# GpSimd's long instructions of an attention stage cut into pieces of 256 columns, and its bias addition spread over four pairs of groups

**Profile.** The page is one execution under the profiler, slowest core; times in us unless marked ns, Lnnn a source line. Parts: engine busy times, 40 slices in busy tenths (PEclk is TensorE's granted clock), DMA queues, the critical chain, the costliest instruction groups (busy, mean ns, idle before and its releaser), DMA issues.

```text
span 256.7 us, 5783 instructions; the slowest of 8 cores (254.1 to 256.7 us)
## 1 busy us (share of the span) xinstructions
PE 225.0 (88%) x2131; PEld 177.4 (69%) x2131; DVE 192.0 (75%) x620; ACT 158.3 (62%) x431; POOL 96.0 (37%) x103
## 2 busy tenths in 40 slices
PE   0595999979999999999699997199998989999795
PEld 0344687868888888888587885198565878868663
DVE  4269759997888999999998785267964799626912
ACT  3144559878888888998759962077948503553210
POOL 0121319886695739766720003200034250340400
PEclk9998899999999999999979999769999999999965
DMA  6999343036210462212000000300000000000000
GB/s 123 264 282 308 121 103 84 0 82 153 68 74 1 142 149 64 64 61 64 4 1 3 1 3 6 127 4 0 3 0 0 0 1 4 0 3 0 3 0 20
DMA packets 7875, 15.33 MB, mean 60 GB/s; under 512 B 1440, under 2 KB 4768, under 8 KB 7840
## 3 DMA queue, kind: packets, MB, share of 16 engines
q1 hardware_dynamic: 7840, 14.89, 20.8%
HBM read 14.75 MB, written 0.13 MB: 58 GB/s over the span
## 4 chain that ended last, share of the span: by engine, by line
PE 56%; DVE 20%; issue 8%; ACT 7%; DMA 3%; POOL 3%; SPq 1%; POOLq 0%; DVEq 0%
PE psT L1532 9%; PE psOK L1471 9%; PE psOK L1479 7%; PE psOK L1546 5%; PE psS L1516 4%; DMA arena<-wk 3%; PE psS L1729 3%; PE psOK L1729 2%; PE psT L1729 2%; DVE arena L1298 2%; PE psOK L1567 2%; DVE stat L913 2%; PE psS L1752 2%; PE psOK L1554 2%; DVE arena L925 2%
## 5 line engine op out<-in xcount | busy, mean ns | idle before, releaser
L722 ACT ACTIVATE arena<-arena 128x256 f32<-128x256 f32 x112 | 55.5, 502 | 0.7 <-DVE arena L1021 0.7
L1021 DVE CUSTOM_DVE_ANT_0 arena<-psS,arena 128x256 f32<-128x256 f32 x128 | 46.5, 419 | 3.8 <-issue 3.8
L524 POOL TENSOR_TENSOR cl<-arena,ch 128x1024 fp32r<-128x1024 f32 x8 | 20.8, 2599 | 40.4 <-DVE ch L967 40.4
L730 ACT COPY arena<-psT 128x512 f32<-128x512 f32 x64 | 33.8, 580 | 2.8 <-PE psT L1532 2.8
L1532 PE MATMUL psT<-cst,arena 128*128 128x128 f32 x256 | 34.2, 277 | 0.5 <-ACT arena L730 0.5
L1532 PEld LDWEIGHTS psT<-cst,arena 128*128 128x128 f32 x256 | 30.0, 142 | 3.1 <-ACT arena L730 0.8
L574 POOL TENSOR_TENSOR arena<-arena,cst 128x256 f32<-128x256 f32 x16 | 11.0, 688 | 39.1 <-DVE arena L1027 39.0
L1448 PE MATMUL psT<-cst,arena 128*128 128x128 f32 x32 | 6.5, 355 | 18.1 <-DVE arena L925 9.8
L1479 PE MATMUL psOK<-wvh,ch 128*128 128x256 f32 x64 | 20.0, 312 | 2.0 <-DVE KL L1004 2.0
L722 ACT ACTIVATION_READ_ACCUMULATOR arena<-arena 128x1 f32 x112 | 21.7, 194 | 0.0
L1546 PE MATMUL psOK<-arena 128*32 128x128 f32 x512 | 21.1, 283 | 0.0
(11 more groups left out here) (242 smaller groups left out, 569.6 us busy)
## 6 DMA issues: line engine op xcount, KB each, us to landing
arena<-ctx_tail SPq DMA_DIRECT2D x8, 512.0 KB, 4.2
win_then_head<-mask_head SPq DMA_DIRECT2D x8, 384.0 KB, 4.3
arena<-mask_tail SPq DMA_DIRECT2D x8, 256.0 KB, 6.9
X<-x SPq DMA_DIRECT2D x4, 256.0 KB, 5.5
win_then_head<-winT SPq DMA_DIRECT2D x1, 1024.0 KB, 12.4
arena<-wqkv SPq DMA_DIRECT2D x1, 768.0 KB, 5.0
late_weights<-woutT SPq DMA_DIRECT2D x1, 512.0 KB, 14.0
arena<-wq SPq DMA_DIRECT2D x1, 256.0 KB, 7.1
```

Source lines behind the costliest of these rows:

```text
L524: pool.tensor_tensor(cl[h][:, :, :], ctx_t[h], ch[h][:, :, :].bitcast(F32), ALU.subtract).then_inc(cl_ready, 1)
L722: act.activation(SM[g % 2][:, k, :], SM[g % 2][:, k, :], ACT.Exp, bias=least(g, k), scale=-1.0, accum_out=sums[:, g % 4, k:k + 1]).then_in ...
L730: act.copy(PT[g % 2][:, 2 * h:2 * h + 2].rearrange("p k t q -> p (k t q)"), psT[h][:, :]).then_inc(pt_ready, 1)
L1021: dve.tensor_tensor_reduce(SM[g % 2][:, k, :], ps_s[k][:, TAIL * (g % 2):TAIL * (g % 2) + TAIL], msk_b[s % 2][:, TAIL * j:TAIL * j + TAIL] ...
```

**Old kernel.**

| what | value |
|---|---|
| median of 3 timed runs | 258.71 us (258.65 to 258.72) |
| the profiled execution | 258.52 us, its span on the slowest core 256.7 us |
| the 8 cores' spans | 254.1 to 256.7 us, mean granted TensorE clock 0.946 to 0.960 |
| busy: PE, DVE, ACT, POOL | 225.0, 192.0, 158.3, 96.0 us |
| stretch 60 to 88 us: PE, DVE, ACT, POOL busy of 28 | 28.00, 24.80, 25.34, 18.22 us |
| stretch 123 to 129 us: PE busy of 6 | 3.96 us, clock 1.00 |
| stretch 129 to 142 us: PE busy of 13 | 12.47 us, clock 0.87 |
| POOL L524, 128x1024, float32 minus high part | 8 of mean 2599 ns |
| POOL L545, the same for the input weight, 128x1024 | 2 of mean 2374 ns |
| POOL L540, 128x256 | 12 of mean 623 ns |
| DVE L1073 (`join_head`), 8 instructions, min/median/max | 946/956/4635 ns |
| DVE L1039 (last step of `attended`), 16, min/median/max | 352/352/2240 ns |
| DVE L972 (split of a 128x512 weight), its second instruction | 0.42 us |

**Computes.**

```python
x = x + cross_attention(layernorm(x), ctx, ctx, mask, wq, bq, wk, bk, wv, bv, wo, bo)
x = x + ssm_layer(layernorm(x), ...)
x = x + guided_attention(layernorm(x), ...)

def cross_attention(query, key, value, mask, ...):
    Q, K, V = heads(query @ wq + bq), heads(key @ wk + bk), heads(value @ wv + bv)
    scores = einsum('bhqd,bhkd->bhqk', Q, K) / sqrt(16)
    scores = where(mask[:, None] == 0, -1e9, scores)      # mask 0 is left out
    return merge(einsum('bhqk,bhkd->bhqd', softmax(scores), V)) @ wo + bo
```

**Modification.** It divides the 128x1024 instructions of `context_low` into four of 256 columns (on both the two chunks and their halves), those of `split_input_weight` into two of 512 (the rounding) and four of 256 (the subtraction), and `mask_values` into four of 256; only the last piece raises the semaphore. The one addition of the bias to all eight tiles of X (128x2048, ahead of the spreading of pair 12) becomes eight of 128x256, two behind the spreading of each of the pairs 10 to 13, and VectorE waits for the tiles that it reads.

```diff
--- before.py
+++ after.py
@@ -383,6 +383,8 @@
         FLAG_AT = WO_AT = GROUPS - SB
         assert len(HEAD_AT) == MC
 
+        BIAS_AT = DUOS - 6
+
 
         WARM_2 = 14
 
@@ -521,7 +523,12 @@
             def context_low(s, h):
 
                 pool.wait_ge(ch_ready, 2 * s + h + 1)
-                pool.tensor_tensor(cl[h][:, :, :], ctx_t[h], ch[h][:, :, :].bitcast(F32), ALU.subtract).then_inc(cl_ready, 1)
+                for c in range(NC):
+                    for k in range(2):
+                        cols = slice(TAIL * k, TAIL * k + TAIL)
+                        low_part = pool.tensor_tensor(cl[h][:, c, cols], ctx_t[h][:, c, cols], ch[h][:, c, cols].bitcast(F32),
+                                                      ALU.subtract)
+                low_part.then_inc(cl_ready, 1)
 
             def pair_queries(s, c):
 
@@ -546,18 +553,29 @@
 
             def split_input_weight(c):
                 pool.wait_ge(w3_in, W3_ALL)
-                split_weight(winh[:, c, :], winl[:, c, :], win_s[:, c, :], w3_split, c)
+                for k in range(2):
+                    cols = slice(HALF * k, HALF * k + HALF)
+                    high = pool.tensor_copy(winh[:, c, cols], win_s[:, c, cols])
+                high.then_inc(w3_split, 1)
+                pool.wait_ge(w3_split, 2 * c + 1)
+                for k in range(4):
+                    cols = slice(TAIL * k, TAIL * k + TAIL)
+                    low_part = pool.tensor_tensor(winl[:, c, cols], win_s[:, c, cols], winh[:, c, cols].bitcast(F32), ALU.subtract)
+                low_part.then_inc(w3_split, 1)
 
             def mask_values(s):
 
                 pool.wait_ge(msk_in[s % 2], 32 * (s // 2 + 1))
-                pool.tensor_scalar(msk_b[s % 2], msk_b[s % 2].bitcast(I32), 0.0, BIG, ALU.is_equal, ALU.mult).then_inc(msk_ready, 1)
-
-            def add_bias():
-                pool.wait_ge(w2_in, W2_ALL)
-                pool.wait_ge(xn_ready, NT)
-                pool.tensor_tensor(X[:, :, :], X[:, :, :], bo_b[:, :].unsqueeze(1).broadcast_to([P, NT, D]),
-                                   ALU.add).then_inc(xbo_ready, 1)
+                for j in range(SB):
+                    m = msk_b[s % 2][:, TAIL * j:TAIL * j + TAIL]
+                    piece = pool.tensor_scalar(m, m.bitcast(I32), 0.0, BIG, ALU.is_equal, ALU.mult)
+                piece.then_inc(msk_ready, 1)
+
+            def add_bias(t):
+                if t == 0:
+                    pool.wait_ge(w2_in, W2_ALL)
+                    pool.wait_ge(xn_ready, NT)
+                pool.tensor_tensor(X[:, t, :], X[:, t, :], bo_b[:, :], ALU.add).then_inc(xbo_ready, 1)
 
             def small_weights():
 
@@ -595,11 +613,12 @@
                     split_input_weight(0)
                 if d == 2:
                     split_input_weight(1)
-                if d == DUOS - 4:
-                    add_bias()
                 if d == DUOS - 3:
                     small_weights()
                 spread_inverse(d)
+                if 0 <= d - BIAS_AT < NT // 2:
+                    add_bias(2 * (d - BIAS_AT))
+                    add_bias(2 * (d - BIAS_AT) + 1)
 
             def general_way():
                 enter_general(pool)
@@ -1041,13 +1060,14 @@
 
             def add_attention(s):
 
-                dve.wait_ge(xbo_ready, 1)
+                dve.wait_ge(xbo_ready, 2 * s + 2)
                 dve.wait_ge(wo_mm, s + 1)
                 dve.tensor_tensor(X1[:, 2 * s:2 * s + 2, :], X[:, 2 * s:2 * s + 2, :], ps_wo, ALU.add).then_inc(x1_ready, 1)
 
             def add_last(t):
 
                 k = t - NT + 2
+                dve.wait_ge(xbo_ready, t + 1)
                 dve.wait_ge(wo_mm, SETS + k)
                 dve.tensor_tensor(X1[:, t, :], X[:, t, :], ps_last[k], ALU.add).then_inc(x1_ready, 1)
                 dve.wait_ge(x1_ready, SETS + k)
```

**Forecast.** TensorE was taken to bound the attention stage. Gains of 3.3, 1.1 and 1.3 us made 5.7; less 0.5 to 0.9 us, net about 5.0 us faster: 253.8 us, range 251.8 to 256.2.

**Outcome.** Change in run time: -2.5%.

The changed kernel takes 252.66 us against 258.72, a ratio of 0.9754 (95% interval 0.9724 to 0.9785), so 6.4 us (5.6 to 7.1) faster. One of its four runs was disturbed (272.36 us) and is left out of the ratio, though not of the median. The profiled execution took 253.1 us, its span on the slowest core is 251.3 us, against 258.52 and 256.7.

The account below looks back on a forecast made before the run.

Parts of the forecast that it names:

- The main cause: Near 123 us, VectorE's mask-head reading could not start during GpSimd's 4.59 us bias addition: 4.63 us against a 0.96 median.
- The effect on TensorE, and its clock: Behind the mask-head reading, TensorE waits 2.04 us, then runs at a lower clock: rounds 11.05 us apart, 3.9 us lost.
- The residual wait: With pieces of 0.6 to 0.7 us, VectorE waits for one at most: 0.6 us taken off each gain.
- The start: Weight split at the start, 2.07 us against 0.42: 1.65 less 0.6, about 1.1 us gained.
- The step of the pair at 53 us: Last step of a pair, 2.24 us against 0.35: 1.9 less 0.6, about 1.3 us gained, no more than TensorE waits.
- The price: GpSimd's chain ending near 38 to 44 us: added starts and VectorE instructions slipping between pieces cost 0.5 to 0.9 us.
- the bias: Dividing the bias addition near 122 us gives back 3.9 less 0.6, so 3.3 us.
- the remainder: All beside the bias, 1.7 us: start about 1.1, step of the pair about 1.3, against 0.5 to 0.9 us back.

**Why the prediction was right, and which of its terms were too small.**

**The main cause.** The prediction said that VectorE's reading of a mask head could not start while GpSimd's 4.59 us bias addition ran. That is what cost most: with the bias alone changed the kernel took 254.3 us against 258.5, 4.0 us of the whole 6.4. What counts is how long the one GpSimd instruction is that this VectorE instruction meets, and not how much GpSimd has to do: eight pieces back to back at the same place gave nearly the same (254.8 us), and so, but for 0.8 us, did leaving the bias whole and reading the mask head one group later (255.3 us). With everything divided but the bias the lock is back, 4.59 us of GpSimd and 4.65 us of VectorE, against 0.95 us alone.

The Trainium skill has the mechanism in "SBUF — State Buffer", section "Who interferes with whom": GpSimd's only port pair is VectorE's second one, and it is "an exclusive lock"; a VectorE instruction with two SBUF inputs contends with a GpSimd instruction that reads SBUF, and so does one in a mode that uses both of VectorE's ports, where one of the two engines holds the pair for a whole instruction and "the other fully blocks". The traces agree for the bias addition: the reading, both of whose inputs are in SBUF, took 4.65 us for 0.95 us of work, and the wait was the rest of the running instruction, not a share of speed.

**The effect on TensorE, and its clock.** The prediction took the loss from two rounds of scores (TensorE's first matmuls on the scores of a pair), 11.05 us apart instead of 7.1, and so counted the pause and the lower clock behind it in one number, 3.9 us. That was right for the slowest core: the rounds are 7.20 us apart after the change, 3.85 us less, and the granted clock of 128 to 132 us went from 0.72 to 1.00. But the fall of the clock is not certain. In the kernel before it came on seven of the eight cores; on core 6 the pause was the same 2.06 us, the granted clock stayed at 1.00, and the rounds lay 9.65 us apart (timeline of core 6):

```profile
125.70 0.39 PE L1516 MATMUL psS<-KH,q_high 32*128 32x256 f32 x4
...
135.35 0.39 PE L1516 MATMUL psS<-KH,q_high 32*128 32x256 f32 x4
```

So of the 3.85 us the pause cost 2.45 and the lower clock 1.4.

**The residual wait, taken too large.** The prediction took 0.6 us off this for one piece that VectorE would still meet. VectorE did meet one (1.50 us instead of 0.95 with the pieces back to back, 0.55 us of waiting), but TensorE was busy 12.00 of the 12 us around it: there a wait of that size fits into VectorE's slack. So 4.0 us came instead of 3.3. In the changed kernel two of the eight readings on each core take 1.50 us, and no round of scores is later for it.

**The start, taken too small.** The prediction gave the split of the key weight near 12 us 1.1 us, as durations alone. On core 4 the rounding got 1.09 us shorter, but the subtraction behind it waited for the next piece and took 1.10 instead of 0.69 us, so 0.68 us remained. What was left out was TensorE. It pauses there until the normalised rows come, and behind that pause it can run at the lower clock. On core 0, timeline and stretch of the kernel before, then after:

```profile
21.94 1.97 PE L1448 MATMUL psT<-cst,arena 128*128 128x128 f32 x8 [4.25 <-DVE arena L925]
```

```profile
18.00:30.00 12.00, 8.06 (x49) 6.42 (x50) 9.27 (x35) 6.06 (x15) 2.76 (x1) 0.72 0.68 199
```

```profile
20.22 1.36 PE L1468 MATMUL psT<-cst,arena 128*128 128x128 f32 x8 [1.96 <-DVE arena L944]
```

```profile
18.00:30.00 12.00, 9.89 (x69) 6.84 (x68) 10.67 (x41) 6.18 (x15) 3.19 (x4) 1.00 0.77 245
```

The pause went from 4.25 to 1.96 us, the granted clock of the 12 us from 0.72 to 1.00, and the same eight transposes from 1.97 to 1.36 us. Five of eight cores kept full clock there after the change, none before (0.72 or 0.86). Their pauses were 1.58 to 2.28 us, those of the other three 2.26 to 4.09, so the length of the pause alone does not tell which it will be. Over the eight cores the round of scores near 36 us came 2.1 us earlier (at 34.0 instead of 36.1 us on the mean). The slowest core of the profiled execution had nothing of this: its weight arrived at 13.65 us, 0.9 us later than before, and its round near 36 us came 0.7 us later. So the metric gets only a part, which changes from run to run. With the context divided alone the kernel was 0.54% faster, about 1.4 us. How much of that is the clock and how much the shorter wait was not separated.

"TensorE: Matmul & The Clock Gate" of the Trainium skill (Part 1) says that the clock has the two levels 2.4 and 1.2 GHz and follows how busy the engine has been. The trace agrees: behind the pause of 4.25 us the granted clock was 0.50, the lower level, from 22 to 26 us; behind the one of 1.96 us it was 1.00 there.

**The step of the pair at 53 us** was given 1.3 us; the prediction added that TensorE waits there at least as long, which none of its rows shows. The rounds of scores show it. Between the scores before it and those behind it the kernel needed 8.74 us (50.54 to 59.28) and after the change 7.20 (51.90 to 59.10): 1.5 us. On the four cores where the step still met a piece and took 0.92 us it is 7.42 to 7.43, so 1.3: here a wait of 0.57 us did reach TensorE, with 0.2 us. With the weight's split divided alone the kernel was 0.56% faster, about 1.5 us, its own cost in GpSimd's chain included.

**The price** was given as 0.5 to 0.9 us, through the GpSimd chain of 38 to 46 us; that chain is 0.85 us longer, and the rounds of scores around it lie 0.67 us further apart. Its terms are the 0.43 us that four pieces of low context need beyond one instruction, 0.13 us for the second rounding, and 0.74 us at the weight's subtraction, which now waits for VectorE's mask conversion; the first spreading, which used to wait for that conversion, is 0.45 us shorter. That conversion is one more VectorE instruction that was held before (2.67 us from 41.47 us, 0.75 after); the prediction does not name it.

**The sum.** 5.0 us were forecast and 6.1 by the medians (6.4 by the ratio) came. The terms that were mis-sized are the bias (3.3 against 4.0) and the remainder (1.7 against 2.3, measured with all but the bias divided: 256.0 us against 258.5). In the traces the surplus of the remainder is at the start, about 2 us on the mean core instead of 1.1, where the prediction counted neither TensorE's pause nor the clock behind it.

**What to carry to other kernels.**

Where a GpSimd instruction of microseconds runs beside a busy VectorE, look for VectorE instructions with all operands in SBUF whose longest duration is far above their median: here the surplus was the rest of the GpSimd instruction. Cutting that one to pieces no longer than VectorE's slack takes the cost away: at 124 us a wait of 0.55 us cost TensorE nothing, at 53 us one of 0.57 cost it 0.2 us. A cut costs GpSimd 0.13 to 0.14 us (2.39 us as one piece, 2.82 as four). Moving the one VectorE instruction that collides does nearly the same for a change of one number. When a pause of TensorE goes, count the clock behind it as well, at every pause and not only at the largest, and as a chance: here it was worth 1.4 us on seven of eight cores and nothing on the eighth.

**What the runs showed of the hardware that was not expected.**

Not every GpSimd instruction holds VectorE. The masks' conversion, one input in SBUF, integers to floats, ran beside the same reading of a mask head without holding it; timeline of the kernel after, core 4:

```profile
69.22 4.77 POOL L571 TENSOR_SCALAR arena<-arena 128x256 f32<-128x256 int32 x4
...
72.10 0.95 DVE L1093 CUSTOM_DVE_ANT_0 win_then_head<-win_then_head 128x768 f32<-128x768 int32 x1
```

In the kernel before, where it was one instruction of 3.65 us from 68.97 us, a last step of a pair within it took its usual 0.35 us at 69.80. The next one, within the conversion from 98.43 us, took 0.64 us at 98.97 (0.42 after the change): 0.3 us longer, with some 2.5 us of the conversion still to run. So the division of the masks removed 0.2 us of waiting in the one place where these traces show any, and made the conversion 1.1 us longer (4.77 against 3.65), off the chain. The section "Who interferes with whom" of "SBUF — State Buffer" in the Trainium skill has a VectorE instruction with two SBUF inputs contend with a GpSimd instruction that reads SBUF, under an exclusive lock; here the measurement decides, and it shows a hold to the end for two-input additions and subtractions of GpSimd, not for this conversion.

Nor is every VectorE instruction held that works in SBUF alone. Held were those with two SBUF inputs and, with one, the rounding of the key weight (2.07 us for 0.42) and VectorE's own mask conversion (2.67 us for 0.7). A reciprocal of 128x8 ran within a whole subtraction of GpSimd at its usual 0.19 us (kernel before, core 4), and layernorm statistics over 128x256, one input in SBUF, at their usual 0.39 us within the pieces (kernel after, core 1):

```profile
37.74 2.39 POOL L524 TENSOR_TENSOR cl<-arena,ch 128x1024 fp32r<-128x1024 f32 x1 [9.97 <-DVE ch L967]
...
39.62 0.19 DVE L1027 RECIPROCAL arena<-arena 128x8 f32<-128x8 f32 x1
```

```profile
12.25 3.41 POOL L529 TENSOR_TENSOR cl<-arena,ch 128x256 fp32r<-128x256 f32 x4 [11.80 <-DVE ch L986]
...
15.05 0.39 DVE L932 BATCH_NORM_STATS2 stat<-X 128x6 f32<-128x256 f32 x1
```

The hold works both ways, by who starts first. In the kernel before, the mask head begun at 109.53 us took 0.95 us and GpSimd's subtraction begun at 109.68 us 3.06 us instead of 2.4. And it can hang on a tenth of a microsecond: with the context divided alone and the weight whole, the step of the pair on core 0 started 0.17 us ahead of GpSimd's subtraction and took 0.35 us, while on core 4 it started 0.09 us behind it and took 2.42 (core 0, then core 4).

```profile
52.71 0.35 DVE L1044 SCALAR_TENSOR_TENSOR XNT<-arena,vec 128x128 f32<-128x128 f32 x1
...
52.88 2.43 POOL L550 TENSOR_TENSOR win_parts<-win_then_head,win_parts 128x1024 fp32r<-128x1024 f32 x1
```

```profile
52.43 2.37 POOL L550 TENSOR_TENSOR win_parts<-win_then_head,win_parts 128x1024 fp32r<-128x1024 f32 x1
...
52.52 2.42 DVE L1044 SCALAR_TENSOR_TENSOR XNT<-arena,vec 128x128 f32<-128x128 f32 x1
```
